# Row-maximum transfers counted per head, and the transpose of the sums placed one maximum earlier in late steps

**Profiler page.** One profiled execution on the slowest core, in us unless ns is written; L12 is line 12 of the kernel. 1 busy time (PEld: TensorE's weight loads), 2 busy tenths in 40 slices (PEclk: granted clock), 3 DMA queues, 4 the chain that ended last, 5 costly groups with the idle time before them and its releaser, 6 DMA issues.

```text
span 322.5 us, 13822 instructions; the slowest of 8 cores (316.8 to 322.5 us)
## 1 busy us (share of the span) xinstructions
PE 304.1 (94%) x6063; PEld 183.0 (57%) x6063; DVE 238.5 (74%) x438; ACT 191.8 (59%) x435; POOL 133.9 (42%) x206
## 2 busy tenths in 40 slices
PE   6899987999999999999999999999999999999992
PEld 6875432766656775555646455565565546644550
DVE  3668974757798768888988868869989998910254
ACT  2114022736567557656685765767878787888830
POOL 5200968255567796445542133214122121312433
PEclk9799998999999999999999999999999999999998
DMA  7974794813113430720201003003010200000003
GB/s 177 314 251 113 161 169 105 236 44 97 56 21 77 139 80 16 225 64 5 83 4 54 2 5 117 5 14 107 5 54 2 56 4 4 4 4 0 4 0 133
DMA packets 17506, 24.28 MB, mean 75 GB/s; under 512 B 5294, under 2 KB 11302, under 8 KB 17318
## 3 DMA queue, kind: packets, MB, share of 16 engines
q1 hardware_dynamic: 16486, 22.22, 25.2%
q10 hardware_dynamic: 960, 1.18, 1.2%
HBM read 17.16 MB, written 6.03 MB: 72 GB/s over the span
## 4 chain that ended last, share of the span: by engine, by line
PE 76%; DVE 8%; DMA 6%; issue 3%; ACT 2%; SPq 2%; POOL 1%; DVEq 0%; ACTq 0%
PE st L926 19%; PE pp L768 18%; PE o_ps L959 17%; PE pp L875 14%; DVE mp L990 5%; PE pp L774 3%; DMA bias_bc<-bias 2%; DMA w_qk<-wqk 2%; PE pp L884 2%; ACT probs L1215 2%; PE pp L903 1%; PE pp L815 1%; DMA k_parts<-parts 1%; DVE y_f L1070 1%; SPq L669 1%
## 5 line engine op out<-in xcount | busy, mean ns | idle before, releaser
L1215 ACT ACTIVATE probs<-st 128x512 f32<-128x512 f32 (+3 forms) x384 | 168.1, 492 | 74.0 <-PE st L926 71.6
L990 DVE TENSOR_REDUCE mp<-pp 128x1 f32<-128x512 f32 (+10 forms) x297 | 172.4, 625 | 38.5 <-PE pp L884 26.0
L926 PE MATMUL st<-q_stack,k_stack 99*32 99x512 bf16 (+14 forms) x1536 | 131.6, 312 | 1.5 <-ACT probs L1215 0.8
L875 PE MATMUL pp<-k_stack,q_stack 96*32 96x512 bf16 (+15 forms) x1432 | 114.7, 314 | 1.8 <-DVE mp L990 1.4
L1300 POOL TENSOR_SCALAR_AFFINE_SELECT probs<-probs 128x512 f32<-128x512 f32 x64 | 40.6, 635 | 103.7 <-ACT probs L1215 103.7
L926 PEld LDWEIGHTS st<-q_stack,k_stack 99*32 99x32 bf16 x1536 | 56.8, 96 | 38.8 <-ACT probs L1215 15.9
L959 PE MATMUL o_ps<-probs,v_ones 128*32 128x512 f32 (+3 forms) x704 | 77.2, 483 | 0.9 <-issue 0.9
L875 PEld LDWEIGHTS pp<-k_stack,q_stack 96*32 96x32 bf16 x1432 | 52.0, 96 | 41.7 <-issue 20.5
L884 PE MATMUL pp<-k_stack,q_stack 128*32 128x32 bf16 (+1 forms) x980 | 48.6, 187 | 2.0 <-issue 2.0
L884 PEld LDWEIGHTS pp<-k_stack,q_stack 128*32 128x32 bf16 x980 | 34.0, 97 | 14.8 <-issue 10.5
L768 PE MATMUL pp<-w_f,xn_T 128*32 128x512 f32 x256 | 33.7, 608 | 1.6 <-DVE y_f L1070 1.4
(11 more groups left out here) (87 smaller groups left out, 255.5 us busy)
## 6 DMA issues: line engine op xcount, KB each, us to landing
q_stack<-q_parts SPq DMA_DIRECT2D x15, 192.0 KB, 3.3
q_parts<-parts SPq DMA_DIRECT2D x9, 256.0 KB, 4.1
x_t<-x SPq DMA_DIRECT2D x8, 256.0 KB, 6.8
out<-x_t SPq DMA_DIRECT2D x8, 256.0 KB, 2.4
q_stack<-q_parts SPq DMA_DIRECT2D x15, 128.0 KB, 3.2
w_qk<-wqk SPq DMA_DIRECT2D x5, 256.0 KB, 9.2
cos_sin<-rope_q SPq DMA_DIRECT2D x2, 512.0 KB, 7.2
w_f<-wf SPq DMA_DIRECT2D x1, 1024.0 KB, 12.3
```

Of the source, the lines that this page charges most:

```text
L875: mm = nc.tensor.matmul(to[rows, 0:own], q_stack[0:DATA_ROWS, n % QBUF, mine], k_stack[0:DATA_ROWS, first // HALF, g, start:start + own], ...
L926: mm = nc.tensor.matmul(st[rows, unit % ST_BANKS, a[j]:b[j]], k_stack[0:ROWS, kt // HT, s % KV, keys_of_strip(kt, j)], q_stack[0:ROWS, s % ...
L990: nc.vector.tensor_reduce(mp[:, n % 2, 0 if edge else 1, block:block + count], got[:, 0:count * width].rearrange("p (b k) -> p b k", b=cou ...
L1215: nc.scalar.activation(probs[:, z % PBUF, h, 0:n], st[:, unit % ST_BANKS, 0:n], ACT.Exp).then_inc(exp_done, 1)
```

**Timings so far.**

- median of 3 runs: 323.64 us (321.8 to 324.69)
- the profiled execution's own time: 324.2 us
- span of its slowest core (core 4): 322.5 us; the others 316.8 to 319.9 us
- TensorE busy: 304.1 us, 94%
- VectorE busy: 238.5 us, 74%
- ScalarE busy: 191.8 us, 59%
- GpSimd busy: 133.9 us, 42%
- chain that ended last: PE 76%, DVE 8%, DMA 6%, issue 3%, ACT 2%

**Task.**

```python
xn = layernorm(x)                          # x: 8 x 1024 x 512, float32
q, k, v = xn @ wq, xn @ wk, xn @ wv        # 32 query heads, 8 key/value heads, 16 wide
q, k = rope(q), rope(k)
b, s, _ = x.shape                          # b = 8, s = 1024 here
scores = einsum('bhqd,bhkd->bhqk', q, k) / 16 ** 0.5
probs = softmax(where(causal, scores, -inf))
attn = einsum('bhqk,bhkd->bhqd', probs, v) @ wo
gate = silu(xn @ (weight * scale[:, None]).T + bias)
out = x + attn * gate
```

**Patch.** The semaphores of the row-maximum transfers are counted per query head instead of per query buffer. TensorE waits, ahead of the first scores of each head in a step, for that head's transfer alone. ScalarE, before it overwrites `m_rows`, waits for all four. In `run`, the transpose of a step that has ended keeps its place after the maxima that stand ahead of the last `PV` in the order; from step index 10 on it is placed one maximum earlier. If no maximum stands ahead of it, it comes first, as before.

```diff
--- before.py
+++ after.py
@@ -248,6 +248,7 @@
 TURNED = {o: n for n, o in enumerate(ACT_T)}
 _chunks = [o[1:] for o in ORDER if o[0] == "C"]
 _jobs = [job for n, (job, _) in enumerate(_chunks) if job not in [j for j, _ in _chunks[n + 1:]]]
+TURN_AHEAD = 10
 TURNED_JOBS = [("E", 0, 0), ("O", 0, 0), ("K", 0), ("E", 1, 0), ("O", 1, 0)]
 ACT_JOBS = [job for job in _jobs if job[0] in "KEOV" and job not in TURNED_JOBS]
 DVE_JOBS = [job for job in _jobs if job not in ACT_JOBS]
@@ -448,7 +449,7 @@
         k_loaded = sem("k_loaded")
         k_late = [sem(f"k_late{half}") for half in range(2)]
         q_loaded = [sem(f"q_loaded{i}") for i in range(QBUF)]
-        m_loaded = [sem(f"m_loaded{i}") for i in range(QBUF)]
+        m_loaded = [sem(f"m_loaded{h}") for h in range(R)]
         sa_full = sem("sa_full")
         sa_free = sem("sa_free")
         m_step = sem("m_step")
@@ -668,7 +669,7 @@
                 for h in range(R):
                     eng.dma_start(
                         q_stack[DATA_ROWS:ROWS, n % QBUF, h * HALF:(h + 1) * HALF].rearrange("c (b q) -> c b q", q=STRIP),
-                        m_rows[0:3 * BLOCKS, h * STRIP:(h + 1) * STRIP]).then_inc(m_loaded[n % QBUF], 16)
+                        m_rows[0:3 * BLOCKS, h * STRIP:(h + 1) * STRIP]).then_inc(m_loaded[h], 16)
             elif kind == "KEDGE":
                 heads = slice(0, FIRST_HEADS) if n == 0 else slice(FIRST_HEADS, 2 * KV)
                 count = heads.stop - heads.start
@@ -907,9 +908,9 @@
                 s, kt = QUADS[z]
                 first, n = columns(z)
                 unit = R * z + h
-                if z == FIRST[s] and h == 0:
-
-                    pe.wait_ge(m_loaded[s % QBUF], 64 * (s // QBUF + 1))
+                if z == FIRST[s]:
+
+                    pe.wait_ge(m_loaded[h], 16 * (s + 1))
                 if unit >= ST_BANKS:
 
                     pe.wait_ge(exp_done, unit - ST_BANKS + 1)
@@ -1088,15 +1089,20 @@
 
             def run(ops, between):
 
-                between = list(between)
-                for op in ops:
-                    if op in SA_AT:
-                        taken(op)
-                        if between:
-                            side(between.pop(0))
-                    elif op[0] == "PV" and op[1] + 1 in FIRST[1:STEPS]:
-
-                        side(("DT", FIRST.index(op[1] + 1) - 1))
+                between, left, ends = list(between), 0, None
+                for n, op in enumerate(ops):
+                    if op[0] == "PV" and op[1] + 1 in FIRST[1:STEPS]:
+
+                        ends = FIRST.index(op[1] + 1) - 1
+                        left = len([o for o in ops[:n] if o in SA_AT]) - (1 if ends >= TURN_AHEAD else 0)
+                if ends is not None and left <= 0:
+                    side(("DT", ends))
+                for n, op in enumerate(op for op in ops if op in SA_AT):
+                    taken(op)
+                    if between:
+                        side(between.pop(0))
+                    if n + 1 == left:
+                        side(("DT", ends))
                 for name in between:
                     side(name)
 
@@ -1177,8 +1183,8 @@
                     nc.scalar.copy(parts[:, n % 2, part, :, cols], ev[:, n % 2, :, cols]).then_inc(part_copied[n], 1)
                 elif kind == "M":
 
-                    if n:
-                        act.wait_ge(m_loaded[(n - 1) % QBUF], 64 * ((n - 1) // QBUF + 1))
+                    for done in m_loaded if n else []:
+                        act.wait_ge(done, 16 * n)
                     act.wait_ge(m_turned, n + 1)
                     nc.scalar.copy(m_rows[0:3 * BLOCKS, :], bank_of(name)[0:3 * BLOCKS, 0:P]).then_inc(m_copied, 1)
                 elif kind == "T":
```

**Forecast.** TensorE, 94% busy, was taken to bound the kernel where the change acts. Gains of 0.3 + 0.6 + 0.3 = 1.2 us at most, half counted, gave 323.64 - 0.6 = 323.0 us, range 321.4 to 324.6 us.

**After the run.** New time over old: 0.9938, so faster.

| | before | changed |
|---|---|---|
| median of all 20 runs | 324.16 us | 321.99 us |
| ratio of the runs | | 0.9938, 95% interval 0.9918 to 0.9958 |
| profiled execution / span of its slowest core | 324.2 / 322.5 us (core 4) | 321.51 / 319.8 us (core 6) |
| spans of the eight cores | 316.8 to 322.5 us | 314.6 to 319.8 us |
| TensorE, VectorE busy | 304.1, 238.5 us | 301.6, 238.4 us |

The medians and highest times take in some disturbed runs, which the ratio leaves out. The gain is 0.62%, which is 2.0 us of 323.64 (1.4 to 2.7 by the interval).

What follows compares the result with a forecast made beforehand.

Steps and rivals of the forecast that it cites:

- 1.2 us at most: Full sum of the forecast gain: 0.3 us for the transfers plus 0.6 and 0.3 us for the transposes.
- three transposes of the sums move: Transposes of o_ps that began at 228.36, 246.08 and 263.99 us go ahead of one maximum; steps 13 and 14 unchanged.
- I count half of the gain: Of 1.2 us at most, 0.6 us kept; part returns as bank waits, since the maximum behind frees its bank 0.7 us later.
- 0.3 us for the transfers: First scores of a step: TensorE's one wait for row-maximum transfers, most likely at the last step; all the semaphores can remove.
- 0.6 and 0.3 us for the transposes: Weighted sums after moved transposes: 0.56 us of "issue" given back at the first, 0.3 us at the other such wait.
- the three further waits per step: Added waits on TensorE for each head's transfer, and those on ScalarE, taken as free.
- The worst case that it named: All three transposes, 0.7 us each, delay a just-in-time bank release, nothing won: 325.7 us; slower by over 1% given 0.03.

**Why the prediction was right, and where its sum was too small.**

The change took 2.0 us off (ratio 0.9938, interval 0.9918 to 0.9958; 1.4 to 2.7 us), from 324.16 to 321.99 us in the medians. The forecast was 323.0 us, 0.6 us less than the 323.64 us known then, in a range of 321.4 to 324.6 us. The direction and the range held, and the size was too small: even its full sum, "1.2 us at most", lies under what was measured. That the time fell into the range owes something to the range's width, 1.6 us to either side of a forecast gain of 0.6 us.

**The main cause: the sums' buffer is freed earlier.** The forecast said that three transposes of the sums move, in steps 10, 11 and 12, and that TensorE's first weighted sums of the next step had waited for two of them, 0.6 and 0.3 us. This held. Here are those weighted sums in the kernel before (core 4, start, us, instruction, and in brackets the wait):

```profile
229.17 1.06 PE L959 MATMUL o_ps<-probs,v_ones 128*32 128x512 f32 x8 [0.56 <-issue]
...
246.89 1.06 PE L959 MATMUL o_ps<-probs,v_ones 128*32 128x512 f32 x8
...
264.80 1.07 PE L959 MATMUL o_ps<-probs,v_ones 128*32 128x512 f32 x8 [0.36 <-issue]
```

From the transpose that ends step 9 to the one that ends step 13 the kernel took 73.87 us before and 72.81 us after, 1.06 us less. With the earlier transposes alone the kernel had 72.80 us there and a ratio of 0.9964, which is 1.2 us (0.3 to 2.0 by the interval) of the 2.0 us. Put one maximum later than they had been, the same transposes made the stretch 75.67 us and the kernel 0.43% slower than before. The wait that the profile filed under "issue" was 0.56 us, 0 and 0.36 us at the three places before, 0 at all three after, and 1.16, 0.43 and 0.95 us with the later ones. The 0.9 us that the forecast read for them was within 0.2 us of what the stretch gave. The transpose of step 11 had cost nothing, so moving it gained nothing.

**The step that failed: "I count half of the gain".** The forecast had summed 0.3 us for the transfers and 0.6 and 0.3 us for the transposes, and took half of it away because the maximum that now stands behind the transpose frees its bank 0.7 us later, and TensorE might wait for that bank. TensorE's waits for maxima were 1.4 us before and 1.4 to 1.6 us after, and from 200 to 300 us, where the transposes moved, there were none in either, on any core. The delay was there (0.6 to 0.7 us on one maximum), but no bank was wanted in that time. Nothing was given back, and the term should have been zero. Waits of the same kind elsewhere in the kernel are no evidence that a delay will turn into one here; the question is whether the delayed piece's bank is the next one wanted.

**The second miss: the transfers were priced on one core, at 0.3 us, and put at the last step.** The forecast read TensorE's wait for the row-maximum transfers on core 4, the slowest. First the same sum on core 6, then the one wait of core 4, both of the kernel before:

```profile
PE st L926 <- DMA q_stack<-m_rows: 1.4, 2, 1.1
```

```profile
71.57 0.39 PE L926 MATMUL st<-q_stack,k_stack 99*32 99x512 bf16 x4 [0.31 <-DMA q_stack<-m_rows]
```

The 0.3 us stood at 71.57 us, at the second step's first scores, not at the last step. The other seven cores had a second wait of 0.7 to 1.1 us at the very first scores. The slowest core had none there because TensorE had stood still for 1.96 us just ahead of them ("issue"), and its transfers had landed meanwhile. A wait that is missing on the slowest core can be hidden by the very delay that makes it the slowest. With a wait for each head's transfer by itself, the first scores came 1.2 us sooner after the copy of the maxima.

**Part of that 1.2 us arrived.** With the per-head semaphores alone the ratio was 0.9996 (0.9971 to 1.0020), 0.1 us by the slowest core and at most 0.9 us by the interval; the mean span of the eight cores fell by 0.6 us (plus or minus 0.3). On top of the transposes they were worth 0.8 us, by 0.9938 against 0.9964, with intervals that overlap. With the whole change but the first step waiting for all four transfers, the ratio was again 0.9964. So the traces place what they give at the first step, and the times put it between 0.1 and 0.8 us without telling these apart. The two parts measured alone add up to 1.3 us of the 2.0; the 0.7 us between lies within the intervals, and whether the parts help each other is open.

Two places took the rest. TensorE now reaches the transposes of the last token tiles before VectorE has normalised them, and waits 0.48 us per core for that. With two norms placed one maximum earlier, that wait fell to zero and the stretch to the end of step 0 was 0.44 us shorter, though waits for maxima there rose from 0.08 to 0.34 us per core and the ratio did not change measurably (0.9934 against 0.9938). And from the end of step 0 to the end of step 4, all six profiles with semaphores per head took 49.9 to 50.3 us in the mean of the cores, against 49.6 us before and with the earlier transposes alone. That time lies in TensorE's busy time (48.6 to 49.2 us against 48.4 and 48.3) and not in its waits, which were 1.0 to 1.2 us in all eight. The forecast took the three further waits per step as free; this does not bear it out, though whether the waits themselves cost it was not tested. For the per-head semaphores alone an estimate from these figures comes out at what the mean of the cores shows: 1.2 and 0.3 us won at the first two steps, 0.4 us lost at the norms and 0.5 us up to step 4, 0.6 us in all.

**What stays open.** With head-by-head waits at the first step only, every later step waiting for all four transfers, and the transposes in their old places, the kernel was 0.47% slower than before (interval 0.11% to 0.82%). The trace shows no sufficient reason, and it is of that kernel's fastest execution. The end of the kernel, from the last full transpose on, was 0.4 to 0.6 us shorter in all seven profiles than in the one of before (mean of the cores), whatever was changed; with one profile of before this may be chance, and it is counted for neither part.

**The chances.** The measured 0.62% lies within the 1% to which the forecast gave 0.92. The worst case that it named (all three transposes delay a bank that was just in time, 325.7 us) did not come: it asked for more waits for maxima behind the transposes, and there were none.

**What to carry to other kernels.**

Where a single buffer passes from one engine's group to the next, ask what its consumer does in the moment before it frees it: one unrelated 0.6 us instruction ahead of the releasing one cost 0.56 and 0.36 us at two of three places, under the name "issue", and a second one cost 0.60, 0.43 and 0.59 us more. To test such a wait, move the suspected releaser by one instruction and see whether the wait follows. Read the waits of all cores before pricing one, since the slowest core can have its own delay instead of the wait that binds the others. And follow a gain at the start of a kernel to the engine that TensorE meets next: of 1.2 us won there, 0.1 to 0.8 us reached the end of the slowest core.

**What the runs showed of the hardware.**

The layer norm of one tile on VectorE (128x512, one SBUF input, into SBUF) has several durations. In the kernel before, the last two of the eight tiles take 0.54 us each, on every core, while the fifth and the sixth take 1.93 and 1.50 us, on every core. In the changed kernel one of the last two took up to 1.63 us as well. Here it is on core 4, with GpSimd's timeline of the same core behind it:

```profile
55.63 1.62 DVE L1022 TENSOR_SCALAR xn<-x_t,mean_var,rstd 128x512 f32<-128x512 f32 x1
...
57.61 0.53 DVE L1022 TENSOR_SCALAR xn<-x_t,mean_var,rstd 128x512 f32<-128x512 f32 x1
```

```profile
54.35 1.28 POOL L1265 TENSOR_TENSOR gate<-gate,y_f 128x512 f32<-128x512 f32 x1
55.70 1.27 POOL L1268 TENSOR_TENSOR gate<-gate,y_f 128x512 f32<-128x512 f32 x1
```

GpSimd's product ended at 56.97 us and the norm at 57.25 us. All the slow norms end about 0.28 us after the GpSimd instruction that they meet. So do the two slow ones of the kernel before; on core 4 they follow each other (VectorE, then GpSimd):

```profile
36.04 3.35 DVE L1021 TENSOR_SCALAR xn<-x_t,mean_var,rstd 128x512 f32<-128x512 f32 x2
```

```profile
35.31 2.38 POOL L551 TENSOR_TENSOR ev<-ev,cos_sin 128x1024 f32<-128x1024 f32 x1
37.77 1.34 POOL L554 TENSOR_TENSOR ev<-ev 128x512 f32<-128x512 f32 x1
```

GpSimd's second product ended at 39.11 us and the second norm at 39.39 us. It goes the other way too. On core 1 of the changed kernel a GpSimd product began at 53.67 us, within a norm (53.51 to 54.05 us), and took 1.50 us instead of 1.27; the next norm, begun at 54.63 us, ended 0.28 us after it and took 0.83 us. So one of the two holds the other off; they don't share. The Trainium skill's "SBUF — State Buffer", section "Who interferes with whom", states this as a rule: VectorE's `tensor_scalar` in a mode with two ports and a GpSimd instruction want the same pair of ports, and the second to come is blocked until the first has finished. The trace agrees on the blocking, by these durations. On who comes first it agrees where the two bars begin well apart; on core 4 of the changed kernel the blocked norm's bar begins 0.07 us ahead of the GpSimd product's, so a bar's start does not tell who holds the ports. That this norm runs in such a mode was not tested.

This is the reason for TensorE's waits for the norms. Those waits follow the length of the norm from core to core: 1.14 and 1.15 us where it took 1.62 and 1.63 us, 0.49 us at 0.96, 0.30 us at 0.78, and 0.18 us at 0.83 to 0.84 us. In the kernel before, the same two norms met no GpSimd instruction or only the last 0.3 us of one, and took 0.54 us; with the first scores 1.2 us earlier, they come upon GpSimd's two products for the gate. With the first step waiting for all four transfers, both norms were back at 0.54 us on all eight cores, and the waits were gone.

The four row-maximum transfers, 0.8 us apart at issue, also show that a profile's bar for a transfer is the issue alone: the fourth was issued by 52.44 us on core 6 of the kernel before, and the scores that waited for it started at 53.59 us. The Trainium skill's "Perfetto Trace Analysis", section "Summary: the profiler window per engine type", says the same of such instructions; the trace agrees, with 1.15 us between the two.
